# A transformer-like chain with two expert layers on one core: experts and combinations share a block with what stands before them, with semaphore waits in place of block borders

### What does this kernel compute?

```python
x = x + memory_lookup(group_norm(x))
x = x + shifted_convolution(group_norm(x))
t = to_tokens(x)
t = t + rosa_attention(layer_norm(t))
t = t + ffn2(layer_norm(t))          # 16 experts, top 2, SwiGLU, hidden 512, and a shared expert
t = t + causal_attention(layer_norm(t))  # 8 heads, 256 tokens per image
t = t + ffn3(layer_norm(t))          # 8 experts, top 2, ReLU with biases, hidden 512
return from_tokens(t)
```

### What was edited?

`experts` and `combine` become the classes `Experts` and `Combine`, with a method for each engine that holds what was that engine's body. `experts_and_combine` opens one block for the first experts and the first combination; each engine's body calls one after the other. `causal_attention` creates both for the second layer in its own block and calls their methods at the end of each engine's body, so that attention, second experts and last combination are one block. Three block borders go: after the first experts, after the attention stage, after the second experts. The borders ahead of the first experts, and between the first combination and the attention stage with `reuse_semaphores`, stay.

In their place stand waits. SP waits for all eight `stored` semaphores ahead of the fetches of a combination. A new semaphore `tabled`, which Vector increments after `tables()` and ahead of `weights()`, is awaited by SP, POOL, ScalarE and TensorE ahead of the second experts. SP also waits for the four `sent` semaphores there, which POOL waited for before. TensorE waits for `xt_ready` and `y_ready` of all tiles ahead of the last combination. POOL keeps its wait for the stores at the end of its part.

The second experts take the PSUM banks of the attention stage (c_ps_x, c_ps_o, c_ps_q, c_ps_k and the two banks of c_ps_s), and the output turns take the experts' first four banks. The buffer act_g is only made for the first layer.

```diff
+class Experts:
+    def __init__(self, s, m, xs_dram, ys_dram, keep, banks=None):
...
+        self.act_g = s.sb(f"{name}_act", [P, 2, HID]) if m.swiglu else None
...
+        if banks is None:
+            banks = [s.ps(f"{name}_eps{i}", [P, 512]) for i in range(4 + 2 * len(m.up))]
+        self.ps_x, self.ps_y = banks[0:2], banks[2:4]
+        self.ps_up = [banks[4 + 2 * k:6 + 2 * k] for k in range(len(m.up))]
...
+class Combine:
...
+            self.ps_t = ex.ps_x + ex.ps_y
...
+    def sync(self, sp):
+        for u in range(XR):
+            sp.wait_ge(self.ex.stored[u], 16 * self.m.tiles // XR)
+        for n in range(tiles // LOT):
+            if n >= 4:
+                sp.wait_ge(added, TOPK * LOT * (n - 3))
+            fetch(sp, ys_dram, y[:, n % 4], n, fetched[n % 4])
...
+    def tensor(self, pe):
+        pe.wait_ge(self.ex.xt_ready, self.m.tiles)
+        pe.wait_ge(self.ex.y_ready, self.m.tiles)
+        for b in range(B):
+            pe.wait_ge(added, TOPK * LOT * (b // 2 + 1))
...
+def experts_and_combine(nc, m, xs_dram, ys_dram, keep, tiles):
+    with ExitStack() as ctx:
+        s = Space(nc, ctx, keep.spent)
+        ex = Experts(s, m, xs_dram, ys_dram, keep)
+        co = Combine(s, m, ex, ys_dram, keep, tiles)
+        block = ctx.enter_context(nc.Block())
+        @block.sync
+        def _(sp):
+            ex.sync(sp)
+            co.sync(sp)
...
+        @block.vector
+        def _(dve):
+            ex.vector(dve)
+            co.vector(dve)
...
 def causal_attention(...)
+        tabled = s.sem("n_tabled")
+        ex = Experts(s, nxt, xs_dram, ys_dram, keep,
+                     [ps_x, ps_o, ps_q, ps_k, ps_s[:, 0, :], ps_s[:, 1, :]])
+        co = Combine(s, nxt, ex, ys_dram, keep, NT, out)
...
             sp.wait_ge(pads_in, 16 * E)
+            for k in range(4):
+                sp.wait_ge(sent[k], 16 * NT * TOPK // 4)
+            sp.wait_ge(tabled, 1)
+            ex.sync(sp)
+            co.sync(sp)
...
-            for k in range(4):
-                pool.wait_ge(sent[k], 16 * NT * TOPK // 4)
+            pool.wait_ge(tabled, 1)
+            ex.gpsimd(pool)
...
             pad(act, range(E // 2, E))
+            act.wait_ge(tabled, 1)
+            ex.scalar(act)
+            co.scalar(act)
...
             tables()
+            dve.sem_inc(tabled)
             weights()
+            ex.vector(dve)
+            co.vector(dve)
...
             total_of()
+            pe.wait_ge(tabled, 1)
+            ex.tensor(pe)
+            co.tensor(pe)
...
-            experts(nc, own, m2, xs_drams[0], ys_dram, keep)
-        combine(nc, lasting, m2, ys_dram, keep, tiles=EARLY)
+            experts_and_combine(nc, m2, xs_drams[0], ys_dram, keep, EARLY)
...
-                             ([a["m3_w1"]], a["m3_w2"], a["m3_b1"], a["m3_b2"]), xs_drams[1], keep)
-            experts(nc, own, m3, xs_drams[1], ys_dram, keep)
-            combine(nc, own, m3, ys_dram, keep, out=out)
+                             ([a["m3_w1"]], a["m3_w2"], a["m3_b1"], a["m3_b2"]), xs_drams[1], out, keep)
```

More of the change, by code:

```diff
@@ L1919, in _ @@
         def _(sp):
-            for n in range(tiles // LOT):
-                if n >= 4:
-                    sp.wait_ge(added, TOPK * LOT * (n - 3))
-                fetch(sp, ys_dram, y[:, n % 4], n, fetched[n % 4])
-            if out is None:
-                return
-            def store(b, u, early):
-                sp.wait_ge(copied, b + 1)
-                sp.dma_start(out[b].rearrange("c h w -> c (h w)"), image[:, u, :]).then_inc(stored[u], 16)
-            in_turn(sp, B, 4, store)
-            for u in range(4):
-                sp.wait_ge(stored[u], 16 * B // 4)
+            ex.sync(sp)
@@ L1935, in _ @@
+            co.sync(sp)
+        @block.gpsimd
+        def _(pool):
+            ex.gpsimd(pool)
+        @block.tensor
+        def _(pe):
+            ex.tensor(pe)
+        @block.scalar
+        def _(act):
+            ex.scalar(act)
         @block.vector
         def _(dve):
-            for n in range(tiles // LOT):
-                for k in range(TOPK):
-                    dve.wait_ge(fetched[n % 4][k], 16 * (n // 4 + 1))
-                    for i in range(LOT):
-                        j = LOT * n + i
-                        if k:
-                            dve.wait_ge(added, TOPK * LOT * n + i + 1)
-                        dve.scalar_tensor_tensor(keep.t[:, j, :], y[:, n % 4, i, k, :], m.weight[:, k, j:j + 1],
-                                                 keep.t[:, j, :], ALU.mult, ALU.add).then_inc(added, 1)
-                if out is None:
-                    for i in range(LOT):
-                        j = LOT * n + i
-                        dve.wait_ge(added, TOPK * LOT * n + LOT + i + 1)
-                        dve.bn_stats(keep.tbn[:, j, :], keep.t[:, j, :]).then_inc(counted, 1)
@@ L1952, in combine @@
-        if out is None:
-            return
-        @block.tensor
-        def _(pe):
-            for b in range(B):
-                pe.wait_ge(added, TOPK * LOT * (b // 2 + 1))
-                if b >= 4:
-                    pe.wait_ge(copied, b - 3)
-                for h in range(2):
-                    last = pe.transpose(ps_t[b % 4][:, h * P:(h + 1) * P], keep.t[:, 2 * b + h, :], keep.ident[:])
-                last.then_inc(turned, 1)
-        @block.scalar
-        def _(act):
-            def copy(b, u, early):
-                act.wait_ge(turned, b + 1)
-                if not early:
-                    act.wait_ge(stored[u], 4 * (b - u))
-                act.activation(image[:, u, :], ps_t[u][:, 0:T], ACT.Copy).then_inc(copied, 1)
-            in_turn(act, B, 4, copy)
+            ex.vector(dve)
@@ L1993, in lot_of, with causal_attention @@
     return next(lot for lot, (first, count) in enumerate(LOTS) if first <= b < first + count)
-def causal_attention(nc, top, wqk, wv, wout, m, ys_dram, nxt, router, loads, xs_dram, keep):
+def causal_attention(nc, top, wqk, wv, wout, m, ys_dram, nxt, router, loads, xs_dram, out, keep):
     with ExitStack() as ctx:
```

356 lines of the change are left out of this document (201 added, 155 removed).

### What did one profiled run look like?

One profiled execution on the slowest core, in us unless ns is written; L12 is line 12 of the kernel. 1 busy time (PEld: TensorE's weight loads), 2 busy tenths in 40 slices (PEclk: granted clock), 3 DMA queues, 4 the chain that ended last, 5 costly groups with the idle time before them and its releaser, 6 DMA issues. The chain is left out here.

```text
span 1435.5 us, 31817 instructions
## 1 busy us (share of the span) xinstructions
PE 1106.5 (77%) x9500; PEld 890.7 (62%) x9500; DVE 844.0 (59%) x2747; ACT 676.1 (47%) x1475; POOL 609.9 (42%) x873
## 2 busy tenths in 40 slices
PE   4549785888797967393799999548999984489982
PEld 3339553455465756262699999525667663489981
DVE  5754697663658754652355555356565574567764
ACT  3422473563555544161466666315555641355541
POOL 4600243035655533177134444212246667466660
PEclk9859998999999966597799999859999995699995
DMA  2148001100000005311111111124000001222216
GB/s 73 49 78 120 7 29 40 24 13 13 9 11 1 3 2 240 135 54 52 34 49 48 48 48 46 45 77 163 1 10 24 20 20 41 55 61 59 62 55 178
DMA packets 83095, 75.11 MB, mean 52 GB/s; under 512 B 21808, under 2 KB 75824, under 8 KB 81712
## 3 DMA queue, kind: packets, MB, share of 16 engines
q1 hardware_dynamic: 72880, 53.01, 13.4%
q0 software_dynamic: 9984, 20.53, 4.4%
q10 hardware_dynamic: 128, 0.26, 0.1%
HBM read 44.82 MB, written 29.48 MB: 52 GB/s over the span
## 5 line engine op out<-in xcount | busy, mean ns | idle before, releaser
L1782 POOL DMA_INDIRECT ys_scratch<-m_yout,m_xin x152 | 161.3, 1061 | 208.8 <-DVE m_yout L1884 147.8
L1816 PE MATMUL m_eps_up<-m_ext,m_w_up 128*128 128x128 f32 x1856 | 237.5, 279 | 0.7 <-DVE m_w_up L1863 0.7
L1816 PEld LDWEIGHTS m_eps_up<-m_ext,m_w_up 128*128 128x128 f32 x1856 | 222.5, 194 | 2.9 <-issue 1.2
L1826 PE MATMUL m_eps_y<-m_w_down,m_ht 128*128 128x128 f32 x1216 | 160.5, 275 | 0.6 <-DVE m_ht L1876 0.5
L1826 PEld LDWEIGHTS m_eps_y<-m_w_down,m_ht 128*128 128x128 f32 x1216 | 147.8, 192 | 1.0 <-DVE m_ht L1876 0.7
L1837 ACT ACTIVATE m_w_up<-m_up 128x512 f32 x152 | 95.8, 630 | 102.3 <-PE m_eps_up L1816 48.3
L1297 POOL TENSOR_TENSOR a_z<-a_y,a_peak 128x16 f32<-128x16 f32 (+31 forms) x64 | 67.6, 1057 | 105.7 <-DVE a_peak L1208 94.1
L2326 DVE TENSOR_REDUCE c_peak<-c_ps_s 128x2 f32<-128x256 f32 (+1 forms) x128 | 65.3, 552 | 80.4 <-PE c_ps_s L2617 79.9
L1840 ACT ACTIVATE m_w_down<-m_down 128x512 f32 x152 | 94.4, 621 | 17.4 <-PE m_eps_y L1826 17.2
L2165 POOL TENSOR_SCALAR_AFFINE_SELECT c_e<-c_e 128x256 f32<-128x256 f32 x128 | 49.2, 409 | 123.2 <-ACT c_e L2242 123.1
L1201 DVE SCALAR_TENSOR_TENSOR a_y<-a_y,a_ps_row 128x1 f32<-128x1 f32 (+51 forms) x256 | 72.3, 282 | 38.7 <-POOL a_z L1297 29.5
(11 more groups left out here) (394 smaller groups left out, 2595.2 us busy)
## 6 DMA issues: line engine op xcount, KB each, us to landing
m_xin<-xs_scratch SPq DMA_DIRECT2D x152, 64.5 KB, 1.8
xs_scratch<-empty SPq DMA_DIRECT2D x12, 516.0 KB, 11.0
m_y<-ys_scratch SPq DMA_DIRECT2D x22, 256.0 KB, 5.0
m_up<-in_m_gate SPq DMA_DIRECT2D x2, 2048.0 KB, 7.5
m_up<-in_m_up SPq DMA_DIRECT2D x2, 2048.0 KB, 11.9
m_down<-in_m_down SPq DMA_DIRECT2D x2, 2048.0 KB, 23.7
a_q_in<-q_scratch SPq DMA_DIRECT2D x80, 32.0 KB, 1.7
c_rows<-ys_scratch SPq DMA_DIRECT2D x10, 256.0 KB, 3.6
```

The lines of the kernel that those rows point to most:

```text
L1782: pool.indirect_dma_start(ys_dram, bass.IndirectOffsetOnAxis(xin[:, u, C:C + 1].bitcast(U32), 0), yout[:, u, :], None).then_inc(stored[u], 16)
L1816: last = pe.matmul(ps[u % 2][:, k * P:(k + 1) * P], w[:, u % 2, k * P:(k + 1) * P], xt[:, u % 2, :], start=True, stop=True)
L1826: last = pe.matmul(ps_y[u % 2][:, 0:C], ht[:, u % 2, k, :], w_down[:, u % 4, k, :], start=(k == 0), stop=(k == KC - 1))
```

### How fast was the old version?

| | us |
|---|---|
| median of 3 runs | 1439.09 (1438.96 to 1439.64) |
| the profiled execution, its time | 1437.34 |
| its span, from the first to the last instruction | 1435.5 |
| TensorE matmul busy | 1106.5 (77%) |
| VectorE busy | 844.0 (59%) |
| ScalarE busy | 676.1 (47%) |
| POOL busy | 609.9 (42%) |
| first experts, first load to last store issue | 688.8 to 920.1 |
| first combination, first fetch to last statistics | 929.5 to 940.9 |
| attention stage, first to last instruction of an engine | 942.4 to 1229.1 |
| second experts, first load to last store issue | 1236.3 to 1398.9 |
| last combination, first fetch to last output | 1407.9 to 1435.5 |

### What was expected?

Each of three block borders was taken to hold all engines 5 to 7 us on POOL's DRAIN. Gains of 6.9 + 4.4 + 6.2 = 17.5 us gave 1419.8 for the profiled execution, 1421.6 at the median; range 1417.5 to 1430.

### What happened to the run time?

Change in run time: -1.2%.

The changed kernel takes 1423.67 us (median of five runs, 1421.52 to 1429.13), the kernel before 1439.64 beside it (1438.96 to 1440.69): a ratio of 0.9884, interval 0.9866 to 0.9902, 16.7 us by the ratio. The forecast was 1421.6 with a range of 1417.5 to 1430, so both held. The profiled execution of the changed kernel took 1429.13 us. That is the highest of its five; the spans of the other four are 1419.4 to 1422.9. The seams therefore have to be read on their own, apart from the span.

What follows compares the result with a forecast made beforehand.

Steps and rivals of the forecast that it cites:

- A: Border from first experts to their combination: first fetch at about 922.55 in place of 929.46, 6.9 us gained.
- B: Border from attention to second experts: loads begin at about 1231.05 in place of 1235.5, 4.4 us gained (3.9 to 4.6).
- five passed waits: At B, SP's waits on sent and tabled, already passed when reached: taken at 0.2 us for all five.
- C: Border from second experts to last combination: first fetch at about 1401.65 in place of 1407.91, 6.2 us gained.
- DRAIN of 136 DMAs: POOL's DRAIN after 64 sends and 72 stores: 11.1 us by extrapolation, under a last combination of 27.6 us.
- (a): Rival at both combinations: the DRAIN holds up Vector's adds, 3.6 us and 8.2 us, giving 1433.4; chance 0.07.
- (b): Rival: POOL pays at each indirect DMA past the 80th of a stretch, 4.5 us at most, 1426.1; chance 0.07.
- (c): Rival: stores each late from some store of the long stretch on, making the kernel slower; chance 0.06.
- (d): Rival, no net effect: the DRAIN counts only while other DMA traffic rests, up to 1438.4 us; chance 0.04.

Runs made afterwards that it cites:

- alone: Kernel before with only one of the three borders taken out: A ratio 0.9952, B 0.9974, C 0.9949 (1435.1, 1436.2, 1433.7 us against 1441.63).
- the second measurement: The changed kernel's same source run again, unaltered, against the kernel before: 1426.83 us against 1440.84, ratio 0.9898 (0.9878 to 0.9919).

### Why was the prediction right?

**A.** Predicted 6.9 us, measured 7.0 in the trace and 6.9 alone. First fetch with the last landing, DRAIN of 6.6 under the combination, its end 5.2 us ahead of the block's (predicted 5.1).

**B.** Predicted 4.4 (3.9 to 4.6), measured from the cast 5.2 and 5.0, and 3.7 alone (1.6 to 5.8 by its interval). What was too small is the part made of the pads and the five passed waits. SP's pads, kernel before (line L2103) and changed kernel (line L2150):

```profile
L2103 SPq DMA_DIRECT2D xs_scratch<-xs_scratch x4: 536/538/707, 1223.6 to 1227.7; - x4
```

```profile
L2150 SPq DMA_DIRECT2D xs_scratch<-xs_scratch x4: 537/538/707, 1224.0 to 1228.1; - x4
```

The last pad is issued 0.4 us ahead of the cast before and 0.7 ahead of it now, 0.3 us that belong to no edit. SP was past the pads 3.1 us after that issue before (1227.7 to 1230.8); now its register load itself comes 2.9 us after it (1228.1 to 1231.0). The passed waits, taken at 0.2 us, show no time.

**C.** Predicted 6.2, measured 6.7 and 7.4 alone. The prediction put SP's fetch where POOL got past its waits, 1401.6, which is 2.7 us after the start of the last store; at A it was 2.4. The store landed 2.2 us after its start in both kernels, and the fetch now comes 2.31 after it. POOL was 0.4 us behind the landing there, SP is 0.1. Why POOL was late at this one place is not shown.

**The DRAIN of 136 DMAs was mis-sized:** 11.1 us were extrapolated from 64, 72 and 80, measured 6.19. The line holds to 112 (9.205 us) and is broken at 136; the break at 113 is an estimate from the long step. It changed nothing, since the last combination of 29 us hides either.

**Rivals.** (a), Vector locked out, fell. The combinations' adds, changed kernel (line L1957) and kernel before (line L1944):

```profile
L1957 DVE SCALAR_TENSOR_TENSOR tokens<-m_y,m_weight,tokens x88: 335/346/353, 929.7 to 1419.1; 128x128 f32<-128x128 f32 x88
```

```profile
L1944 DVE SCALAR_TENSOR_TENSOR tokens<-m_y,m_weight,tokens x88: 328/347/352, 932.5 to 1428.4; 128x128 f32<-128x128 f32 x88
```

The first add begins at 929.74, in the middle of the DRAIN (926.9 to 933.5), and none takes over 353 ns. No row shows the DRAIN holding Vector up.

(b), a price that POOL pays at each indirect DMA past the 80th of a stretch (an estimate, (136 - 80) x 0.081 = 4.5 us at most, which makes 1426.1): no run shows it. POOL's issues in the second experts keep a median of 0.98 us to the last (952 to 1208 ns over all 152 of both layers). What the runs show in its place is a single step, behind the 113th, that is 1.5 to 2.5 us longer, and a next DRAIN that is as short as for 61 fewer. That step cost 1 to 2 us in the second experts and at nothing in the first.

(c), stores that are each late from some store of the long stretch on (slower), fell: no run shows them. In the changed kernel's profile the 50th store of the second experts starts 4.29 us after the 49th, and the 22 steps behind it take 2.00 us on average, 2.01 in the kernel before. What is different at the 113th, and which DMAs the 61 are, no row says.

(d), the DRAIN stretched by other traffic, fell: 6.585 us under the fetches of the combination, at a DMA share of 0.85 (237 GB/s), and 6.585 in the kernel before, at 0.00.

**What was not foreseen** is the size of the scatter that covers the rest. 18.9 us came out of the seams, and 14.7 to 16.7 us of that show in the ratios of the whole (14.7 from the second measurement). That the forecast of 1421.6 lies within 2.1 us of 1423.67 is in part luck: the seams gave 1.4 us more than the 17.5 predicted, and the stages between took more than that back. The mechanism, fetches and loads that leave with the last landing while the DRAIN runs beside them, is what the traces show. The clock in attention's tail takes part of the difference in some executions; the single parts, which add up to 18.0, suggest that little more of it is the change's own than the 1 to 2 us of the long step. That last point is argued from intervals 4 to 6 us wide, and not shown.

### What carries over to other kernels?

A block's end in which GpSimd has issued indirect DMAs cost 0.081 us for each of them here (up to 112), if something urgent waits for that border: read POOL's DRAIN row at each block's end, and ask what stands behind it. To get rid of it, a border without the DRAIN served as well as merged blocks (0.9888 against 0.9884 and 0.9898), with two changed lines, provided that waits on the DMAs' own semaphores order the data. Look at all such borders: the one that this change left standing was worth another 5.3 us in the trace.

### What did the runs show of the hardware?

- POOL's DRAIN takes 0.11 us and 0.081 for each indirect DMA of 128 rows since the last one, up to 112 of them: 32 give 2.7 us, 64 give 5.29, 72 give 5.94, 80 give 6.59, 104 give 8.55, 112 give 9.21. A DRAIN right behind another takes 0.046 us. Neither Vector's adds nor SP's fetches beside it change that (6.585 us for 80 with both, and without), and 32 cost the same with the last send still on its way. The memory stage's 32 gathers left 2.9 to 3.0 us, 0.2 to 0.3 above the count.
- Between the 113th and the 114th indirect DMA without a DRAIN POOL's step is once 1.5 to 2.5 us longer, and the next DRAIN is as short as for 61 fewer: 136 give 6.19 to 6.24 us, 144 give 6.84. POOL's idle time before that store is at most 3.27 us, against the 4.9 that 61 would cost in a DRAIN (61 x 0.081). Part of it is time in which POOL would have waited anyway, so the stop's full length isn't known from these rows.
- The granted clock of attention's tail falls from 1.00 to 0.50 39 to 41 us ahead of the cast in nine executions and 52 to 53 ahead in three, and not by the edit: the changed kernel's attention has both. The three took 287.8 to 289.0 us in attention, eight of the nine 285.6 to 286.7.
